# A six-stage decoder kernel: each stage's inputs are loaded while an earlier stage runs, and the recurrent stage's vectors come as rows

## What was changed

The public functions of the first five stages now only note their arguments; the last one runs all six stages in order. Four classes reserve the inputs' tiles before the stage that uses them and load them on SyncE's queue: the first cross-attention's inputs and its first two context groups at the end of SyncE's program of the recurrent stage; those of the tile, self-attention, second cross-attention and expert stages at the head of SyncE's program of the first cross-attention, ahead of its context groups 2 to 7. GpSimd makes the masks and clears the padded tile at the head of the recurrent stage. The blocks of preparation in the cross-attention stages are gone: the weights are turned at the head of the main block, and the values, the centring of the output weights and the output bias move behind the first sequence's scores. The recurrent stage's vectors are loaded as 53 rows of 128, turned by one transpose, and copied to columns. A stage waits for all its loads at once. Five blocks that clear semaphores are added at the end. Not shown are the removal of an unused negation of a bias, renamed tiles, and buffers of self-attention that reuse part of the padded tile.

```diff
-def min_gru(nc, const, xT, x, Wp, bp, g1, Whg, bhg, Wo, bo, g2, gf, Wf, bf):
+def min_gru(nc, const, *arguments):
+    const["stages"].append(arguments)
+
+
+def min_gru_stage(nc, const, next_early, xT, x, Wp, bp, g1, Whg, bhg, Wo, bo, g2, gf, Wf, bf):
...
             @block.sync
             def _(sp):
-                cols = lambda v, n: v.rearrange("(n p) -> p n", p=P)
-                for u in range(U):
-                    sp.dma_start(xin[u][:, :, :], x[u * GB:(u + 1) * GB].rearrange("b t d -> t b d")).then_inc(x_loaded[u].sem, DMA)
-                    if u == 0:
-                        sp.dma_start(wp[:, :], Wp).then_inc(first_loaded.sem, DMA)
-                        sp.dma_start(bp_c[:, :], cols(bp, KH), allow_slow_non_contiguous=True).then_inc(first_loaded.sem, DMA)
...
-                ):
-                    sp.dma_start(dst, src, allow_slow_non_contiguous=True).then_inc(loaded[NL].sem, DMA)
+                sp.dma_start(xin[0][:, :, :], x[0:GB].rearrange("b t d -> t b d")).then_inc(x_loaded[0].sem, DMA)
+                by_row = (bp.rearrange("(k p) -> k p", p=P), bhg.rearrange("l (k p) -> (l k) p", p=P), bo.rearrange("l (k p) -> (l k) p", p=P),
+                          g1.rearrange("l (k p) -> (l k) p", p=P), g2.rearrange("l (k p) -> (l k) p", p=P),
+                          gf.rearrange("(k p) -> k p", p=P), bf.rearrange("(k p) -> k p", p=P))
+                for (name, n), src in zip(VECTORS, by_row):
+                    sp.dma_start(rows[FIRST[name]:FIRST[name] + n, :], src).then_inc(rows_loaded.sem, DMA)
+                sp.dma_start(wp[:, :], Wp).then_inc(first_loaded.sem, DMA)
+                sp.dma_start(wf[:, :, :], Wf.rearrange("(k p) n -> p k n", p=P)).then_inc(loaded[NL].sem, DMA)
+                sp.dma_start(xin[1][:, :, :], x[GB:2 * GB].rearrange("b t d -> t b d")).then_inc(x_loaded[1].sem, DMA)
                 with sp.Fori(0, ITER - 1) as i:
...
                         src = x[bass.ds((i + 1) * (U * GB) + u * GB, GB)].rearrange("b t d -> t b d")
                         sp.dma_start(xin[u][:, :, :], src).then_inc(x_loaded[u].sem, DMA)
+                next_early.load(sp)
...
 
-                pe.wait_ge(loaded[NL].sem, loaded[NL].after(0, 7))
+                pe.wait_ge(rows_loaded.sem, len(VECTORS) * DMA)
+                nc.tensor.transpose(ps_out[1][:, 0:NROWS], rows[:, :], const["ident"][0:NROWS, 0:NROWS]).then_inc(rows_turned.sem, 1)
+                pe.wait_ge(cols_ready.sem, 1)
...
                     act.dma_start(whg[:, l, :, :], Whg[l].rearrange("(k p) n -> p k n", p=P)).then_inc(loaded[l].sem, DMA)
                     act.dma_start(wo[:, l, :, :], Wo[l].rearrange("(k p) n -> p k n", p=P)).then_inc(loaded[l].sem, DMA)
-                act.wait_ge(loaded[NL].sem, loaded[NL].after(0, 7))
-                nc.scalar.mul(nbg_c[:, :, :], bhg_c[:, :, :], -1.0).then_inc(negated.sem, 1)
-                act.wait_ge(negated.sem, 1)
+                act.wait_ge(cols_ready.sem, 1)
...
             @block.gpsimd
             def _(pool):
+
+                next_early.prepare(pool)
 
...
-                dve.wait_ge(loaded[NL].sem, loaded[NL].after(0, 7))
+                dve.wait_ge(rows_turned.sem, 1)
+                v.tensor_copy(turned_rows[:, :], ps_out[1][:, 0:NROWS]).then_inc(cols_ready.sem, 1)
+                dve.wait_ge(cols_ready.sem, 1)
...
+class CrossEarly:
+
...
+    def load(self, sp):
+        for n, src in enumerate(self.w_src):
+            sp.dma_start(self.raw[:, n, :], src).then_inc(self.loaded.sem, DMA)
+        for n, src in enumerate(self.b_src):
+            sp.dma_start(self.bias[:, n:n + 1], src.rearrange("(p a) -> p a", a=1)).then_inc(self.loaded.sem, DMA)
+        for b in range(GB):
+            sp.dma_start(self.bv_row[:, b, :], self.bv.partition_broadcast(S)).then_inc(self.loaded.sem, DMA)
+        if self.temper:
...
+
+            sp.wait_ge(self.cleared.sem, 5)
+            sp.dma_start(self.mb1[0:MLP, :], b1.rearrange("(p a) -> p a", a=1)).then_inc(self.loaded.sem, DMA)
+            sp.dma_start(self.mb2[0:MLP, :], b2.rearrange("(p a) -> p a", a=1)).then_inc(self.loaded.sem, DMA)
+            sp.dma_start(self.w3raw[0:MLP, :], w3.rearrange("a p -> p a"), allow_slow_non_contiguous=True).then_inc(self.loaded.sem, DMA)
+
+    def load_context(self, sp):
+        for g in range(2):
+            sp.dma_start(self.ctx_in[g][:, :, :], self.context[g * GB:(g + 1) * GB].rearrange("b s d -> s b d")).then_inc(self.ctx_loaded[g].sem, DMA)
+
+    def prepare(self, pool):
+        for z in (self.w1b[:, :, :], self.w2T[:, :], self.w3raw[:, :], self.mb1[:, :], self.mb2[:, :]):
+            pool.memset(z, 0.0).then_inc(self.cleared.sem, 1)
...
+        pool.memset(self.vpad[0:S, :, :, :, :], 0.0).then_inc(self.shaped.sem, 1)
+
...
+class SelfEarly:
+
...
+    def load(self, sp):
+        for n, src in enumerate(self.weights):
+            tall = src.rearrange("(k p) d -> p k d", p=P) if n < 3 else src.rearrange("p (k d) -> p k d", d=P)
+            sp.dma_start(self.raw[:, n, :, :], tall).then_inc(self.loaded.sem, DMA)
+        for dst, src in self.vectors:
+            sp.dma_start(dst, src, allow_slow_non_contiguous=True).then_inc(self.loaded.sem, DMA)
+
...
+def turn_weights(nc, const, tag, pairs, bank, loaded, n_loads):
 
...
             @block.tensor
             def _(pe):
-                for f, (_, _, blocks, a, b, q) in enumerate(fills):
-                    pe.wait_ge(loaded[q - 1].sem, DMA)
+                pe.wait_ge(loaded.sem, n_loads * DMA)
+                for f, (_, raw, k) in enumerate(fills):
...
-def cross_attention(nc, const, tag, xT, context, wq, bq, wk, bk, wv, bv, wo, bo, turn, temper=None):
+def cross_attention(nc, const, *arguments, **more):
+    const["stages"].append((arguments, more))
+
+
+def cross_attention_stage(nc, const, early, later, next_cross, tag, xT, context, temper):
...
             return [(at_[0] + "_out" * read, n // GB + at_[1], 0)]
 
-        ORDER = [("bo", 0, 0), ("bo_out", 0, 0)]
-        for kind in ("context", "keys", "queries", "values"):
+        ORDER = []
+        for kind in ("context", "keys", "queries"):
             ORDER += [(kind, 0, 0), (kind + "_out", 0, 0)]
         ORDER += [("kbd", 0, 0)]
         for n in range(B + LA + 4):
             g, r = n // GB, n % GB
+            if n == 1:
...
-                loads = [(bias["q"][:, :], bq.rearrange("(p a) -> p a", a=1)), (bias["k"][:, :], bk.rearrange("(p a) -> p a", a=1)),
-                         (bias["o"][:, :], bo.rearrange("(p a) -> p a", a=1)), (bv_row[:, 0, :], bv.partition_broadcast(S))]
-                if not turn:
-                    loads += [(w[n][:, :], a) for n, a in zip("qkvo", (wq, wk, wv, wo))]
-                for dst, src in loads:
-                    sp.dma_start(dst, src).then_inc(loaded.sem, DMA)
-                if temper:
...
-            def _(dve):
-                nc.vector.memset(vpad[:, :, :, :, :], 0.0)
-
-                dve.wait_ge(padded.sem, 2)
-                nc.vector.tensor_reduce(slots[:, :], heads[:, :].rearrange("p (j i) -> p i j", i=TILE4), AX.X, ALU.add)
-                dve.wait_ge(loaded.sem, (N_LOADS + (5 if temper else 0)) * DMA)
-                for c in range(1, GB):
-                    nc.vector.tensor_copy(bv_row[:, c, :], bv_row[:, 0, :])
-
-                nc.vector.tensor_reduce(mid[:, :], w["o"][:, :], AX.X, ALU.add).then_inc(centred.sem, 1)
...
-                for g in range(NG):
-                    if g >= 2:
-                        sp.wait_ge(misc_mm.sem, MISC["context", g - 2] + 1)
+                for stage in later:
+                    stage.load(sp)
+                for g in range(2, NG):
+                    sp.wait_ge(misc_mm.sem, MISC["context", g - 2] + 1)
                     sp.dma_start(ctx_in[g % 2][:, :, :], context[g * GB:(g + 1) * GB].rearrange("b s d -> s b d")).then_inc(ctx_loaded[g % 2].sem, DMA)
+                if next_cross:
+                    sp.wait_ge(misc_mm.sem, MISC["context", NG - 1] + 1)
+                    next_cross.load_context(sp)
...
+                    for r in range(2):
+                        for k in range(2):
+                            last = turn_(ps_t[r][:, k * P:(k + 1) * P], early.raw[:, 2 * r + k, :], ident[:, :])
+                        last.then_inc(w_turned.sem, 1)
+                    turn_(ps_a[0:MLP, 0:MLP], early.w2raw[:, :], ident[0:MLP, 0:MLP]).then_inc(w_turned.sem, 1)
+                    pe.wait_ge(w_kept.sem, 3)
...
                     dve.wait_ge(misc_mm.sem, MISC[kind, g] + 1)
 
+                if early.turn:
+                    dve.wait_ge(w_turned.sem, 1)
+                    v.tensor_copy(weights[:, 0:2, :].rearrange("p k d -> p (k d)"), ps_t[0][:, 0:2 * P]).then_inc(w_kept.sem, 1)
+                    dve.wait_ge(w_turned.sem, 3)
...
                 for kind, n, c in ORDER:
-                    if kind == "bo_out":
+                    if kind == "centre":
+
+                        if early.turn:
```

(86 more changed lines are left out.)

312 lines of the change are left out of this document (159 added, 153 removed).

## The program it belongs to

```python
def _L0_attn_ref(...):      # recurrent: 4 layers, HID = 256, DI = 384
    h = x @ Wp + bp
    for i in range(L):
        xn = rmsnorm(h, g1[i], HID)
        hg = xn @ Whg[i] + bhg[i]
        hid, gate = (hg[..., :DI], hg[..., DI:])
        ...
        gru = out_scan[:, 1:, :] @ Wo[i] + bo[i]
        h = gru + h
        h = rmsnorm(h, g2[i], HID) + h
    h = rmsnorm(h, gf, HID)
    return h @ Wf + bf
...
x = _layernorm(x + _L0_attn_ref(x, ...))                   # recurrent stage
x = _layernorm(x + _L0_xattn_ref(x, ctx_1024, ctx_1024, ...))  # cross-attention, 16 heads of 8, softmax with a temperature from a small MLP
x = _layernorm(x + _L0_ffn_ref(x, ...))                    # routed tiles: 64 tiles, tables looked up by tile
x = _layernorm(x + _L1_attn_ref(x, ...))                   # self-attention, 16 heads of 64
x = _layernorm(x + _L1_xattn_ref(x, ctx_1024, ctx_1024, ...))  # cross-attention, plain softmax
x = _layernorm(x + _L1_ffn_ref(x, ...))                    # eight experts with a capacity of 100
```

## Where the time went without the edit

| quantity | value |
|---|---|
| median time of 3 executions | 1966.23 us (1959.42 to 1967.46) |
| profiled execution | 1969.08 us, span in the trace 1967.4 us |
| granted TensorE clock, mean | 0.916 |
| TensorE (PE) busy | 1662.6 us (85%) |
| VectorE (DVE) busy | 1277.6 us (65%) |
| ScalarE (ACT) busy | 1203.5 us (61%) |
| GpSimd (POOL) busy | 471.6 us (24%) |
| DMA | 16.77 MB in 36804 packets; 15334 of them under 512 B |

### Profiler output for the unedited kernel

The page is one execution under the profiler, slowest core; times in us unless marked ns, Lnnn a source line. Parts: engine busy times, 40 slices in busy tenths (PEclk is TensorE's granted clock), DMA queues, the critical chain, the costliest instruction groups (busy, mean ns, idle before and its releaser), DMA issues. The chain is left out here.

```text
span 1967.4 us, 28934 instructions
## 1 busy us (share of the span) xinstructions
PE 1662.6 (85%) x10514; PEld 950.8 (48%) x10514; DVE 1277.6 (65%) x1731; ACT 1203.5 (61%) x2567; POOL 471.6 (24%) x396
## 2 busy tenths in 40 slices
PE   3999999999999735888776856999999999589976
PEld 1444444444343312666554523666666666356655
DVE  0778777777777629888717442666566666388854
ACT  2777787778777613878852343565555556267764
POOL 0111011111111105767610000222222223145540
PEclk9999999999999956899985687999999999689987
DMA  4000000000000000000000010000000000000001
GB/s 123 1 11 1 0 6 6 0 0 0 0 0 1 0 18 7 8 5 2 2 4 0 1 43 1 1 1 1 1 1 1 1 1 1 17 9 9 2 3 48
DMA packets 36804, 16.77 MB, mean 9 GB/s; under 512 B 15334, under 2 KB 35520, under 8 KB 36672
## 3 DMA queue, kind: packets, MB, share of 16 engines
q1 hardware_dynamic: 32512, 9.11, 2.1%
q10 hardware_dynamic: 4160, 5.90, 0.9%
HBM read 12.90 MB, written 2.10 MB: 8 GB/s over the span
## 5 line engine op out<-in xcount | busy, mean ns | idle before, releaser
L1998 POOL TENSOR_TENSOR self_probs<-self_probs,self_rz 128x1024 f32<-128x1024 f32 x64 | 121.3, 1895 | 535.6 <-DVE self_rz L2026 535.6
L525 POOL TENSOR_SCALAR gru_decay<-gru_zgate 128x512 f32<-128x512 f32 x96 | 75.5, 786 | 591.0 <-ACT gru_zgate L478 565.6
L1973 ACT ACTIVATE self_probs<-self_scores,self_neg 128x128 f32<-128x128 f32 x512 | 181.4, 385 | 16.7 <-DVE self_neg L2021 16.7
L389 PE MATMUL gru_gate<-gru_xn,gru_whg 128*128 128x512 f32 x384 | 182.2, 597 | 3.5 <-DVE gru_xn L568 3.5
L393 PE MATMUL gru_hid<-gru_xn,gru_whg 128*128 128x512 f32 x384 | 180.5, 592 | 0.0
L401 PE MATMUL gru_out<-gru_y,gru_wo 128*128 128x512 f32 x384 | 178.1, 599 | 0.7 <-DVE gru_y L596 0.7
L1137 ACT ACTIVATE x_pt<-x_turned 77x512 f32<-77x512 f32 x256 | 137.4, 585 | 63.5 <-PE x_turned L1035 62.3
L1035 PE MATMUL x_turned<-const_ident,x_probs 128*77 128x128 f32 x1024 | 143.8, 285 | 23.4 <-POOL x_probs L1186 12.3
L1035 PEld LDWEIGHTS x_turned<-const_ident,x_probs 128*77 128x77 f32 x1024 | 116.2, 151 | 75.5 <-POOL x_probs L1186 26.9
L591 DVE SCALAR_TENSOR_TENSOR gru_ghid<-gru_hid,gru_half_c,gru_sighid 128x512 f32<-128x512 f32 x96 | 71.8, 748 | 113.4 <-ACT gru_sighid L479 113.3
L596 DVE TENSOR_TENSOR_SCAN gru_y<-gru_decay,gru_value 128x516 f32<-128x516 f32 x96 | 118.3, 1232 | 3.3
(11 more groups left out here) (359 smaller groups left out, 3566.9 us busy)
## 6 DMA issues: line engine op xcount, KB each, us to landing
gru_whg<-in_L_attn_Whg ACTq DMA_DIRECT2D x4, 768.0 KB, 10.4
x_ctx_in<-in_ctx SPq DMA_DIRECT2D x16, 154.0 KB
gru_xin<-in_x SPq DMA_DIRECT2D x8, 256.0 KB, 2.9
out<-moe_y SPq DMA_DIRECT2D x8, 256.0 KB, 2.3
gru_wo<-in_L_attn_Wo ACTq DMA_DIRECT2D x4, 384.0 KB, 11.3
self_w_raw<-in_L_attn_Wq SPq DMA_DIRECT2D x1, 512.0 KB, 6.1
self_w_raw<-in_L_attn_Wk ACTq DMA_DIRECT2D x1, 512.0 KB, 6.9
self_w_raw<-in_L_attn_Wv SPq DMA_DIRECT2D x1, 512.0 KB, 9.3
```

The costliest lines, as they stand in the source:

```text
L389: mm(ps_gate[n % 2][:, :], whg[:, l, k, DI + c * P:DI + (c + 1) * P], xn[u][:, k, :], start=(k == 0), stop=(k == KH - 1))
L1973: last = f(probs[n % 2][:, a, jj, :], ps_s[n % 2][:, a, jj * T:(jj + 1) * T], ACT.Exp, bias=neg[n % 2][:, a, jj:jj + 1], accum_out=z[n % 2 ...
L1998: pool.tensor_tensor(probs[n % 2][:, :, :, :], probs[n % 2][:, :, :, :], whole, ALU.mult).then_inc(pn_ready.sem, 1)
```

## A guess before measuring

Stages were taken as bound by TensorE and VectorE, their heads by loads that nothing overlaps. Terms 10 + 18 - 7 + 17 + 9 + 3.5 - 2, stated as about 49 to 52 us of 1966, gave 1916 us, range 1902 to 1933.

## Timing with the edit

New time over old: 0.9695, so faster.

The changed kernel takes 1903.1 us (median of 5 executions, 1900.89 to 1915.3) against 1966.23 us for the kernel before (5 executions). The ratio is 0.9695 with a 95% interval of 0.9677 to 0.9714, which is 60 us less (56 to 64; 0.0305 x 1966); the two medians are 63 us apart. The page of the changed kernel: busy times and instructions of the engines, and the packets.

The account below looks back on a forecast made before the run.

Parts of the forecast that it names:

- the second cross-attention's head: Second cross-attention: its head of 19 us keeps some 8 to 9 us, so 9 to 10 us are saved.
- Start: Program start: TensorE idles 25.20 us for column vectors; 512-byte rows land by about 13 us, saving 10 us.
- First cross-attention's head: First scores 31 us after the recurrent stage; remaining steps take about 9 us plus turning weights 2, so 20 us go.
- The steps moved behind the first scores: First cross-attention: centring, now between the first two sequences, takes 2 us back.
- The queue in front of context group 2: First cross-attention: four stages' loads ahead, about 45 issues, take 40 us; TensorE would stand for about 7 us.
- Self-attention's head: Head of 30 us: vectors' wait overlaps 3 us of centring, matrices' landing costs about 6, so 17 us go.
- the way to a slower run: SyncE's queue: context group 2 held back by 60 us more, run about 1976 us; slower by over 0.5%: chance 0.01.

Follow-up runs that it names:

- the copies: Two more copies of self-attention's small vectors queued ahead of context group 2, against the changed kernel: 1928.24 us, ratio 0.9821 to the kernel before.

## Afterwards

### Why the prediction was right, and where its terms were off

**The cause.** The changed kernel is 60 us shorter (a ratio of 0.9695; medians of 1903.1 and 1966.23 us) because stretches at the heads of the stages, in which TensorE waited for loads or for masks and cleared tiles, are gone. Read off the two traces, the heads sum to 57 us: 13 at the start, 17 in the first cross-attention, 19 in self-attention, 6 in the second, 2 each in the tile and expert stages, less 1.6 at the end. Busy times of TensorE, VectorE and ScalarE are the same to within 1%. Undone one at a time, four parts gave back, each to within 6 to 8 us: self-attention's loads at its own head, about 17 us (1924.42); the recurrent stage's vectors by columns, 14 (1919.41); masks and cleared tile at the first cross-attention's head, 11 (1913.79); that stage's own loads at its head, 7 (1912.23). The heads of the second cross-attention, tile and expert stages were not undone by themselves; their share is read from the traces alone.

**The sum.** The prediction was 1916 us, with 1902 to 1933 as the range, and 1903.1 lies near its lower end. Its terms add up to 48.5 to 49.5 us, not quite the 49 to 52 that it states. The heads measured 56.8. Of the 7 to 8 us between, 7 were charged for a new wait that cost nothing. The other errors nearly cancel, which is luck: the start saved 3 us more than forecast and self-attention 2 more, the second cross-attention's head 3 to 4 less and the first's 1 less.

**Start: right, too small.** The prediction let the rows land by 13 us and took 10 us off; they landed at 10.27, and the first normalised group came 13.1 us earlier. The Trainium skill, "DMA: Bandwidth & Descriptors", Specifications, puts the least transfer for full rate at 512 bytes. The rows are just that long, and the trace agrees in direction: with the columns back the packets under 512 bytes rose from 8,545 to 15,400 and TensorE began at 25.04 us instead of 10.27. In that run the column loads held SyncE's queue from 5.05 to 21.81 us, and the last column landed by 24.04.

**First cross-attention's head: right in mechanism.** The prediction counted what stays (context, keys, queries, turned weights: 11 us) and took the rest off. First scores came 9.66 us behind the stage before, 21.8 us sooner. Putting the masks and the clearing back costs 8.6 us at the first scores, one clearing of 6.88 us among them; putting the loads back, the needed ones first, costs 5.3; putting the values ahead of the scores, 1.8. The other 6 us no run undoes. In the trace of before two loads wait behind the clearing, one after the other in blocks of their own (TensorE at 725.94 and 730.09 us); that these waits and the blocks' ends make up the 6 us is argued, not shown.

**The steps moved behind the first scores: mis-sized.** The prediction charged 2 us, for the centring. The gap between the first two scores grew by 5.1. TensorE waits 2.08 us for a shared bank that ScalarE empties late, since its copy of the next keys stands behind an exp of 1.23 us that itself waits for the first scores. Then it runs the values' matmuls for 1.99 us, waits 0.97 us for VectorE to add the value bias, and makes the bias product. Before, it stood 1.42 us in this gap. And 0.9 us of the growth is none of the order's: the matmuls of context and keys in it ran at a granted clock of 0.50, where the trace of before has 1.00 (2.2 us instead of 1.3). With the values ahead of the scores the gap fell by 3 us, 1.8 of which the first scores paid. So of 21.8 us 16.7 were left at the second scores, where 18 were predicted. In the second cross-attention the same order takes 4.9 of the 10.8 us won at the first scores: 5.9 us are left at the fourth, where 9 to 10 were predicted. That its stage ended 9.2 us shorter is in part luck: the last 3 us came at its end, and in the trace with self-attention's loads put back, where this stage is the same code, it took 2.4 us longer (204.5 against 202.2).

**The queue in front of context group 2: the step that failed.** The prediction let four stages' loads keep context group 2 away for 40 us, let TensorE ask for it after 31 (9 us of head, 22 of the first group's scores), and charged 7 us for the wait. The transfer did come late: the issues ahead of it took 31.4 us, and it was there 39.9 us behind the recurrent stage's last result. What was wrong is when it is needed, and what a wait there costs. TensorE asked for it only after 38.0 us, since the steps moved behind the first scores put the later ones off and the fifth scores go first, so it stood 1.97 us. Half a microsecond of that showed at the scores behind it, nothing at those after: VectorE, which sets the pace there, had work all the while. From 716.3 to 745 us its rows follow each other without a gap, and its reduction of the sixth scores came 6.10 us behind that of the fifth, just as in the run in which this transfer was there without a wait. But that room was all but used up. With 14 more issues of small transfers in front, context group 2 came 23.35 us later, VectorE idled 22.16 us, and the run took some 25 us more (1928.24). So about 1 us of room was left, and the danger that the prediction named as the way to a slower run was real in kind.

**Self-attention's head: right.** Predicted 17 us, measured 18.9. The two waits, 8.48 us for the matrices and 15.89 for the small vectors, come back when the loads do, and the product with the value bias stands 30.6 us behind the tile stage's last result again. The Trainium skill, "DMA: Bandwidth & Descriptors", Rules for kernel authors, says to issue a transfer early and wait on its semaphore late. The trace agrees: the same loads, issued about 430 us earlier, made no engine of this stage wait.

**What stays open.** 57 us of heads against 60 (56 to 64) of the run is agreement within the interval, but the bodies are not quite alike. In these two traces the spans differ by 54.0 us, and single stages end up to 3.3 us away from what their heads saved. The tile stage (from xT to xT) took 138.3 us in the changed kernel's profiled execution, at a granted clock of 0.65, and 130.0 to 132.8 us, at 0.68 to 0.71, in the traces of the six other kernels that run the same code there. Six to eight microseconds is a good part of the 12 us by which that profiled execution was longer than the median. Whether the kernel before has such spread in this stage, one profile of it (138.6 us at 0.66) can't tell. Why the clock differs is not shown.

### What to carry to other kernels

Go through a staged kernel's trace by the heads: from the last result of one stage to the first row of the next at which the work is the same again, and ask of each part, load or preparation, whether it needs the stage before. Follow a head's gain on to the third or fourth unit of work, since steps that are moved out of it come back between the first two, and then to the stage's end. When loads are put ahead of a transfer that the present stage needs, ask when it is needed, and whether the engine that sets the pace would run dry: in this kernel about 1 us of room was left, and 23.35 us more of delay left VectorE idle for 22.16. Putting the loads of 4-byte elements behind such a transfer may give room back; it was not tried by itself.

### What the runs showed of the hardware

Issues in SyncE's queue are not of one price. Most took 0.42 to 0.6 us, but the third of three vectors of 4-byte elements took 2.76 us in the changed kernel, and 7.30 us where more copies had just gone; at the program's start, with the vectors by columns, one took 5.63. The loads behind the copies went out in 19.5 us instead of 11.2. The copies were 8,353 packets and delayed context group 2 by 23.35 us, on average 2.8 ns for each (23.35 / 8353), with the 14 issues counted in.

TensorE's pace at the start differed between runs in which its work up to there was the same. A pair of matmuls of 512 columns took 2.07 us from 21.16 us on in the changed kernel, and 1.13 us from 21.41 us on in the run with the masks put back, at a granted clock of 1.00, the level of 2.4 GHz; there the first normalised group came 2.6 us sooner. In that same run such a pair took 2.04 us from 31.22 us on, at a granted clock of 0.50, the level of 1.2 GHz. So the changed kernel's pair ran at the pace of the lower level, although the view of its granted clock reads 1.00 in that stretch. The Trainium skill, "TensorE: Matmul & The Clock Gate", Part 1, calls the lower level the default, which activity releases; these rows agree that both levels occur under the same work.
